# A graph layer and expert layer on one core: mask and row maximum in one VectorE step, layer-norm roots and normalising on GpSimd, and a reordered routing

## What was changed

In the graph half the masked product stays in PSUM. VectorE then does the addition of the negative mask, the negation and the running minimum of each graph with one `tensor_tensor_reduce` (four of 128 x 128 per group); the exponential takes its argument with scale -1. GpSimd loses the addition to the scores. It gains the layer-norm chain of three short operations (variance plus epsilon, negated mean, power of -0.5), and normalises each graph with one `tensor_scalar` that adds and multiplies, in place of two `tensor_tensor` passes over the group. ScalarE's guess and VectorE's Newton steps are gone. The relu writes its PSUM bank in place. In the routing the top two are taken from the scaled weights instead of from their exponentials, the load sum takes the unnormalised weights times the reciprocal, and the place tables are made before the gate weights. The first two graphs' weights are picked by ScalarE instead of VectorE, the products of the second bias stand behind the first hidden products, and the filler counts of the routing go from 4, 2, 1 to 1, 1, 0.

```diff
-WARM = (9, 11, 4, 2, 1, 1)
+WARM = (9, 11, 1, 1, 0)
...
             def normalise(dst, g, par, ln, ready):
 
-                def each(ap):
-                    return ap[:, par, ln * G:(ln + 1) * G].unsqueeze(2).broadcast_to([P, G, D])
-
-                nc.gpsimd.tensor_tensor(by_graph(dst), by_graph(group(x_res, g)), each(neg_mean),
-                                        ALU.add).then_inc(centred[ln], 1)
-                wait(pool, centred[ln], g + 1)
-                nc.gpsimd.tensor_tensor(by_graph(dst), by_graph(dst), each(rstd),
-                                        ALU.mult).then_inc(ready, 1)
+                for j in range(G):
+                    at = ln * G + j
+                    op = nc.gpsimd.tensor_scalar(dst[:, j * D:(j + 1) * D], graph(x_res, g * G + j),
+                                                 neg_mean[:, par, at:at + 1],
+                                                 rstd[:, par, at:at + 1], ALU.add, ALU.mult)
+                op.then_inc(ready, 1)
+
+            def norms(s):
+
+                par = s % 2
+                lo, hi = ln_columns(s)
+                pool.wait_ge(ln_mv_ready, s + 3)
+                wait(pool, xn_ready, min(s + 1, GROUPS))
+                wait(pool, xl_ready, s - 4)
+                nc.gpsimd.tensor_scalar(ln_var[:, par, lo:hi], mv[:, par, lo:hi, 1], LN_EPS, 1.0,
+                                        ALU.add, ALU.mult).then_inc(ln_var_ready, 1)
+                nc.gpsimd.tensor_scalar(neg_mean[:, par, lo:hi], mv[:, par, lo:hi, 0], -1.0, 1.0,
+                                        ALU.mult, ALU.mult)
+                pool.wait_ge(ln_var_ready, s + 3)
+                nc.gpsimd.tensor_tensor(rstd[:, par, lo:hi], ln_var[:, par, lo:hi],
+                                        neg_half[:, lo:hi], ALU.pow).then_inc(ln_ready, 1)
 
             def step(i, c):
                 s = 2 * i + c
-                g = s - 1
-                if live(g) and not is_last(g, GROUPS):
-                    wait(pool, scores_masked, g + 1)
-                    wait(pool, neg_mask_ready, g + 1)
-                    nc.gpsimd.tensor_tensor(score[:, :], score[:, :], neg_mask[:, :],
-                                            ALU.add).then_inc(score_ready, 1)
                 g = s + 1
                 if live(g):
                     wait(pool, ln_ready, g + 1)
                     wait(pool, xnT_in_psum, g - 1)
                     normalise(xn[:, (c + 1) % 2, :], g, (c + 1) % 2, 0, xn_ready)
-                if live(s):
-                    pool.wait_ge(adj_in[c % 2], 16 * (i + c // 2 + 1))
-                    wait(pool, score_ready, s)
+                g = s
+                if live(g):
+                    pool.wait_ge(adj_in[g % 2], 16 * (g // 2 + 1))
+                    wait(pool, max_ready, g - 1)
+                    nc.gpsimd.tensor_scalar(neg_mask[:, g % 2, :], adj_sb[:, g % 2, :], -1.0, NEG,
+                                            ALU.add, ALU.mult).then_inc(neg_mask_ready, 1)
+                if chained(s):
+                    norms(s)
                 g = s - 3
                 if live(g) and not is_last(g, GROUPS):
                     wait(pool, ln_ready, g + 6)
                     wait(pool, xlT_in_psum, g - 1)
                     wait(pool, xl_saved[(c + 1) % 2], 16 * (i + (c - 3) // 2))
                     normalise(xl[:, (c + 1) % 2, :], g, c % 2, 1, xl_ready)
-                g = s
-                if live(g):
-                    nc.gpsimd.tensor_scalar(neg_mask[:, :], adj_sb[:, c % 2, :], -1.0, NEG,
-                                            ALU.add, ALU.mult).then_inc(neg_mask_ready, 1)
-
-            run_steps(pool, step, -1, 6, 14, GROUPS + 3)
+
+            pool.wait_ge(const_ready, 3)
+            for s in range(-2, GROUPS + 3):
+                step(0, s)
...
...
                 for j in range(G):
                     last = nc.scalar.activation(
                         prob[:, j * P:(j + 1) * P], score[:, j * P:(j + 1) * P], ACT.Exp,
-                        bias=neg_max[:, par, j:j + 1], accum_out=den[:, par, j:j + 1])
+                        scale=-1.0, bias=neg_max[:, par, j:j + 1], accum_out=den[:, par, j:j + 1])
...
 
             def relu_y(g, par):
                 act.wait_ge(y_in_psum, g + 1)
                 act.wait_ge(rden_ready, g + 1)
-                wait(act, x1_ready, g)
                 for j in range(G):
-                    last = nc.scalar.activation(rel[:, j * D:(j + 1) * D],
+                    last = nc.scalar.activation(b_y[:, j * D:(j + 1) * D],
                                                 b_y[:, j * D:(j + 1) * D], ACT.Relu,
                                                 scale=rden[:, par, j:j + 1])
...
-                def guess_rstd():
-                    lo, hi = ln_columns(s)
-                    act.wait_ge(ln_chain, CHAIN1 * (s + 2) + 2)
-                    wait(act, ln_ready, s + 2)
-                    nc.scalar.activation(log_var[:, lo:hi], var_eps[:, lo:hi],
-                                         ACT.Ln).then_inc(log_ready, 1)
-                    act.wait_ge(log_ready, s + 3)
-                    nc.scalar.activation(rough[:, lo:hi], log_var[:, lo:hi], ACT.Exp,
-                                         scale=-0.5).then_inc(guess_ready, 1)
-
-                if is_last(s - 3, GROUPS):
-                    guess_rstd()
...
             act.wait_ge(route_dve, 2)
-            nc.scalar.activation(rt[:, 1, :], rt[:, 0, :], ACT.Exp, bias=r1[:, 0:1],
+            nc.scalar.activation(rt[:, 1, :], rt[:, 0, :], ACT.Exp, scale=-1.0, bias=r1[:, 0:1],
                                  accum_out=r1[:, 1:2]).then_inc(route_act, 1)
             keep_xlT(GROUPS - 1)
-            act.wait_ge(route_dve, 8)
+            act.wait_ge(route_dve, 10)
             nc.scalar.activation(rt[:, 5, :], rt[:, 4, :], ACT.Exp, bias=r1[:, 3:4],
                                  accum_out=r1[:, 4:5]).then_inc(route_act, 1)
-            act.wait_ge(route_dve, 12)
+            nc.scalar.activation(r1[:, 9:11], rt[:, 9, 0:TOP], ACT.Exp,
+                                 bias=r1[:, 3:4]).then_inc(route_act, 1)
+            act.wait_ge(route_dve, 14)
             nc.scalar.activation(r1[:, 7:8], r1[:, 6:7], ACT.Exp,
                                  scale=r1[:, 5:6]).then_inc(route_act, 1)
 
             nc.scalar.preload_act_table(ACT.Gelu)
+
+            act.wait_ge(experts_ready, 1)
+            act.wait_ge(w1_in, 16)
+            act.wait_ge(cols_ready, 2)
+            at = places(mybir.EngineType.Activation, w1_at, 0, FIRST, W1C)
+            for b in range(FIRST):
+                for k in range(TOP):
+                    op = nc.scalar.activation(w1_pick[:, b, k, :],
+                                              w1_sb[:, bass.ds(at[b * TOP + k], W1C)], ACT.Copy)
+                op.then_inc(first_picked, 1)
...
-                def refine(n):
-
-
-                    if not chained(s):
-                        return
-                    y, t, v = rough[:, lo:hi], newton_t[:, lo:hi], var_eps[:, lo:hi]
-                    if n == 0:
-                        dve.wait_ge(guess_ready, s + 3)
-                        nc.vector.tensor_tensor(t, y, y, ALU.mult).then_inc(ln_chain, 1)
-                    elif n == 1:
-                        dve.wait_ge(ln_chain, CHAIN1 * (s + 2) + 3)
-                        nc.vector.scalar_tensor_tensor(t, t, -0.5, v, ALU.mult,
-                                                       ALU.mult).then_inc(ln_chain, 1)
-                    else:
-                        dve.wait_ge(ln_chain, CHAIN1 * (s + 2) + 4)
-                        nc.vector.scalar_tensor_tensor(rstd[:, par, lo:hi], t, 1.5, y, ALU.add,
-                                                       ALU.mult).then_inc(ln_ready, 1)
-
...
-                def row_max(ready, count):
-                    wait(dve, prob_ready, s - 2)
-                    dve.wait_ge(ready, count)
-                    nc.vector.tensor_reduce(neg_max[:, odd, :], by_graph(score[:, :]), AX.X,
-                                            ALU.max, negate=True).then_inc(max_ready, 1)
+                def row_max(g):
+
+                    wait(dve, prob_ready, g)
+                    dve.wait_ge(scores_masked, g + 1)
+                    dve.wait_ge(neg_mask_ready, g + 1)
+                    for j in range(G):
+                        cut = slice(j * P, (j + 1) * P)
+                        op = nc.vector.tensor_tensor_reduce(
+                            score[:, cut], b_s[:, cut], neg_mask[:, g % 2, cut], -1.0, LARGEST,
+                            ALU.add, ALU.min, neg_max[:, g % 2, j:j + 1])
+                    op.then_inc(max_ready, 1)
 
                 def graph_layer_out(g):
                     dve.wait_ge(rel_ready, g + 1)
-                    nc.vector.tensor_tensor(group(x_res, g), group(x_res, g), rel[:, :],
+                    nc.vector.tensor_tensor(group(x_res, g), group(x_res, g), b_y[:, :],
```

(144 more changed lines are left out.)

## The computation

```python
# graph layer, on xn = layernorm(x)
v, q, k = relu(xn @ Wv + bv), relu(xn @ Wq + bq), relu(xn @ Wk + bk)
scores = einsum('bnh,bmh->bnm', q, k)
att = softmax(scores * mask - NEG * (1.0 - mask), axis=2)
x = x + relu(att @ v @ Wo + bo)
# expert layer, on xl = layernorm(x)
logits = mean(xl, axis=1) @ Wr + br
routing_weights = softmax(logits)
expected_loads = routing_weights.sum(axis=0) * (N / B)
scale = where(expected_loads > capacity, capacity / expected_loads, 1.0)
routing_weights = softmax(routing_weights * scale)
top_w, top_i = top_k(routing_weights, 2); top_w = softmax(top_w)
y = sum over the two experts of top_w * (gelu(xl @ W1 + b1) @ W2 + b2)
x = x + layernorm(y + xl) * gamma + beta
```

## Baseline

| what | before |
|---|---|
| time, median of 3 | 280.65 us (280.45 to 280.83) |
| the profiled execution's own time | 281.67 us |
| span of its profile | 279.5 us |
| busy PE / DVE / ACT / POOL | 255.4 / 239.6 / 182.5 / 159.6 us |
| granted TensorE clock, mean | 0.966 of full |
| granted clock at 146 to 150, 150 to 154, 154 to 158, 158 to 162 us | 0.50, 0.83, 0.60, 0.98 |
| transposes of xl on the chain of waits | start at 67.94, 83.44 and 98.94 us, two steps apart each time |
| TensorE in the stretch 162 to 279 us | 108.63 of 117.00 us busy |

### One profiled run, no edit

The page is one execution under the profiler, slowest core; times in us unless marked ns, Lnnn a source line. Parts: engine busy times, 40 slices in busy tenths (PEclk is TensorE's granted clock), DMA queues, the critical chain, the costliest instruction groups (busy, mean ns, idle before and its releaser), DMA issues.

```text
span 279.5 us, 6588 instructions
## 1 busy us (share of the span) xinstructions
PE 255.4 (91%) x1784; PEld 214.3 (77%) x1784; DVE 239.6 (86%) x880; ACT 182.5 (65%) x593; POOL 159.6 (57%) x170
## 2 busy tenths in 40 slices
PE   8689999999999999998869999999999999999970
PEld 6257766766666666676756999999999999999970
DVE  3667999999999999878965247899999999999996
ACT  2358888888888888888322466666666666666630
POOL 4656499777787778863410035555555555555552
PEclk9899999999999999999986799999999999999996
DMA  7721424324142222248010576677786776876212
GB/s 206 195 62 43 131 75 133 96 68 123 41 148 75 77 76 76 77 140 238 38 76 27 171 246 208 206 230 238 223 240 208 233 229 205 251 214 224 80 40 75
DMA packets 50313, 40.13 MB, mean 144 GB/s; under 512 B 3675, under 2 KB 45750, under 8 KB 50278
## 3 DMA queue, kind: packets, MB, share of 16 engines
q1 hardware_dynamic: 48128, 35.83, 40.7%
q10 hardware_dynamic: 2054, 3.68, 5.0%
q0 software_dynamic: 96, 0.20, 0.2%
HBM read 14.90 MB, written 4.23 MB: 68 GB/s over the span
## 4 chain that ended last, share of the span: by engine, by line
PE 54%; DVE 20%; POOL 9%; issue 7%; ACT 6%; DMA 3%; DVEq 0%; POOLq 0%; ACTq 0%
PE bank_q L1051 5%; PE bank_k L1051 5%; PE bank_p L1051 5%; PE bank_s L1062 5%; PE bank_y L1051 5%; PE bank_v L1062 5%; PE bank_w L1062 5%; PE bank_t L1062 4%; DVE var_eps L701 3%; POOL xl L379 3%; DMA x_res<-in_x 3%; ACT prob L468 3%; PE bank_y L926 2%; POOL xl L382 2%; PE bank_q L972 2%
## 5 line engine op out<-in xcount | busy, mean ns | idle before, releaser
L856 DVE SCALAR_TENSOR_TENSOR xl_res<-xl_res,mv,gamma_bc 128x128 f32<-128x128 f32 x64 | 34.8, 547 | 0.0
L429 POOL TENSOR_SCALAR z_var<-mv 128x4 f32<-128x4 f32 (+1 forms) x17 | 3.3, 195 | 53.0 <-DVE mv L849 52.9
L418 POOL TENSOR_TENSOR xl_res<-xl_res,b2bc 128x512 f32<-128x512 f32 x15 | 19.6, 1303 | 21.2 <-DMA b2bc<-bias_scratch 21.2
L379 POOL TENSOR_TENSOR xl<-x_res,neg_mean 128x512 f32<-128x512 f32 x15 | 19.1, 1272 | 21.1 <-issue 11.6
L566 ACT ACTIVATE hT<-bank_q,w_pick 128x128 f32<-128x128 f32 x64 | 18.3, 368 | 16.2 <-PE bank_q L1051 16.2
L866 DVE SCALAR_TENSOR_TENSOR x_res<-xl_res,rstd,x_res 128x128 f32<-128x128 f32 x64 | 28.1, 478 | 0.0
L468 ACT ACTIVATE prob<-score,neg_max 128x128 f32<-128x128 f32 x64 | 25.0, 414 | 1.2 <-DVE neg_max L645 1.2
L391 POOL TENSOR_TENSOR score<-score,neg_mask 128x512 f32<-128x512 f32 x15 | 19.0, 1269 | 10.5 <-DVE score L665 8.8
L566 ACT ACTIVATE hT<-bank_y,w_pick 128x128 f32<-128x128 f32 x64 | 18.3, 368 | 10.3 <-PE bank_y L1051 10.3
L566 ACT ACTIVATE hT<-bank_k,w_pick 128x128 f32<-128x128 f32 x64 | 18.3, 368 | 10.2 <-PE bank_k L1051 10.2
L566 ACT ACTIVATE hT<-bank_p,w_pick 128x128 f32<-128x128 f32 x64 | 18.3, 369 | 9.7 <-PE bank_p L1051 9.7
(11 more groups left out here) (131 smaller groups left out, 762.4 us busy)
## 6 DMA issues: line engine op xcount, KB each, us to landing
w_pick<-w_sb SPq DMA_DIRECT2D x124, 129.0 KB, 2.6
x_res<-in_x SPq DMA_DIRECT2D x16, 256.0 KB, 3.2
adj_sb<-in_adj SPq DMA_DIRECT2D x16, 256.0 KB, 3.3
xl_res<-xl SPq DMA_DIRECT2D x16, 256.0 KB, 2.4
out<-x_res SPq DMA_DIRECT2D x15, 256.0 KB, 3.2
b2bc<-bias_scratch ACTq DMA_DIRECT2D x14, 256.0 KB, 3.7
w_sb<-in_L_ffn_W SPq DMA_DIRECT2D x1, 1024.0 KB, 6.0
b2bc<-bias_scratch SPq DMA_DIRECT2D x1, 256.0 KB, 3.9
```

The source lines that it names most:

```text
L379: nc.gpsimd.tensor_tensor(by_graph(dst), by_graph(group(x_res, g)), each(neg_mean), ALU.add).then_inc(centred[ln], 1)
L418: nc.gpsimd.tensor_tensor(group(xl_res, g), group(xl_res, g), b2bc[:, g % ROWS, :], ALU.add).then_inc(res_ready, 1)
L856: vec.scalar_tensor_tensor(graph(xl_res, b), graph(xl_res, b), mv[:, g % 2, j, 0:1], gamma_bc[:, :], ALU.subtract, ALU.mult).then_inc(z_sc ...
```

## Timing with the edit

Run time went down by 2.8%.

| what | before | after |
|---|---|---|
| time, median of five | 280.65 us (278.91 to 281.33) | 272.05 us (271.84 to 273.24) |
| the profiled execution's own time | 281.67 us | 273.24 us |
| ratio, 95% interval | | 0.9719 (0.9678 to 0.9761) |
| span of the profiled execution | 279.5 us | 271.4 us |
| busy PE / DVE / ACT / POOL | 255.4 / 239.6 / 182.5 / 159.6 us | 250.2 / 205.4 / 178.4 / 162.4 us |

A forecast was written before the change was run, and what follows sets the result against it. TensorE was taken to set the graph half's step, apart from a 0.50 us wait for GpSimd, and to limit the expert half. Gains 5.5 + 2.5 + 2 + 2 = 12 us, less 1, gave 269.5 us; range 266 to 274.5.

The forecast's parts named there:

- the steps: Middle of graph half: step falls from 7.75 to 7.25 us as GpSimd's xl comes earlier; 5 to 6 us.
- the start: Start of graph half: score addition no longer delays the next normalising, first normalising loses a pass; 2 to 3 us.
- the drain: End of graph half: VectorE's few-column root operations and one 128 x 512 addition fall away; about 2 us.
- routing and expert start: Less filler, shorter chain, earlier place tables and picks, against about 1 us lost to the clock; net 2 us.
- new waits: Whole kernel: 1 us taken off the summed gain for waits that replace those removed.
- The other term: Start of graph half: the first normalising loses a pass of about 1 us.
- Less filler ahead of the place products: Routing: eight filler pieces stand between the place products and their ready input; less filler gives 1 us.
- the shorter chain: Routing: no exponential ahead of the top two and two small operations fewer; another 1.2 us.
- The third term: Routing: earlier place tables and picks give about 1 us before the first hidden products.
- the clock's loss: Expert start: less filler leaves more expert products at the lower clock level; about 1 us lost.
- The way to a slower end: Graph half: four reducing VectorE operations take 0.7 us each, not about 0.3; step 8.2 us, 283 us; slower chance 0.04.

The follow-up runs named there:

- the fused mask alone, ordered well: Kernel before with only the fused mask and row maximum, GpSimd making the negative mask ahead of the xl normalising: 277.25 us, ratio 0.9896.

## Review

### Why the prediction was right in direction and size, and which steps failed

**The main cause of the gain.** The time fell from 280.65 to 272.05 us because the graph half's step fell from 7.75 to 7.15 us and its start and drain shortened by 1.0 and 2.2 us. The routing kept none of its gain. The new graph half alone, with the routing of before, took 268.85 us against 280.29 us for the kernel before beside it, so it is worth more than the whole gain. The forecast of 269.5 us and the range of 266 to 274.5 us hold the time (280.65 less the forecast's 11 us is 269.65; the rest is rounding). By terms the forecast was 5.5 us for the steps, 2.5 for the start, 2 for the drain, 2 for routing and expert start, less 1 for new waits. The two profiled executions show 5.5, 1.0, 2.25 and -0.7, in all 8.1 us. So the time lies in the range, but the steps behind it do not all stand.

**The steps: the size held, in part by luck, and the reason was half of it.** The prediction said that GpSimd's load makes xl, the normalised input of the expert layer, late by 0.50 us per step, that taking an addition and a pass off it would leave 7.25 us, and that ten to twelve steps gain this. Each step gained 0.60 us, to 7.15, but only eight steps before were 7.75 us long (between transposes of xl at 44.67 and 106.69 us); the last three took 7.1 to 7.2 us already. The two errors nearly cancel. That TensorE and ScalarE set the step afterwards was right: the chain of waits after holds nothing else.

But GpSimd's load hardly moved: 24.99 us over four steps before, 24.42 after, as the roots cost it 1.65 us of a step. GpSimd released TensorE last, but was itself waiting (1.11 us, until just after VectorE had written a root), and VectorE was busy for 30.53 of 31.01 us. That row was to be looked at before naming the culprit. VectorE was that full because two operations of eight columns, the variance plus epsilon and the square of the guessed root, took 1.22 and 0.95 us. Each ended together with the GpSimd operation beside it, the addition to the scores and the second pass over xn, the input of the attention. In the kernel with the fused mask alone, where neither GpSimd operation stood beside them, they took 0.15 and 0.16 us. Both stretched operations lie on the chain of waits before, the addition to the scores does not; so as far as the chain shows, its cost came by way of VectorE. No run separated that from the time it takes on GpSimd.

The Trainium skill, page "SBUF — State Buffer", section "Who interferes with whom", says that VectorE and GpSimd share a pair of SBUF ports as an exclusive lock, that VectorE operations with two SBUF inputs contend with a GpSimd operation that reads SBUF, as do those in a two-port mode, and that the one issued first holds up the other. Most rows agree. With the fused mask alone the residual addition, both inputs in SBUF, began inside a GpSimd pass and took 1.26 us. Before, the same addition began 0.3 us ahead of a GpSimd pass; it took 0.68 us and the pass 1.28 instead of 1.04. One row does not fit so simply: with only the roots and normalising moved, this addition took 0.69 us although GpSimd's power of 1.65 us ran beside it. That the ports are the reason was not tried apart.

**No single part gives the step.** With the roots and normalising alone moved to GpSimd the step grew to 7.88 us and the kernel took 278.02 us: GpSimd was busy for 28.97 of 31.01 us. With the fused mask alone, ordered well, it took 277.25 us with a step of 7.42 us. All of the new graph half together has a step of 7.15 us: GpSimd gives up the addition and has room for the roots, and VectorE gives up the roots. The third part, the relu that stays in PSUM, was never run alone; what share of the last 0.27 us it has is open.

**The start: 1.0 us against 2 to 3 forecast, and the size stays open.** Both profiled executions had a low clock at the start (0.50 at 12 to 14 us), and there the transposes of the third normalised input came 1.0 us earlier. In another execution of the whole change, with no low clock at 11 to 15 us, they began at 17.63 us instead of 19.61: 0.3 us of this 2.0 was there before the clock, at the transposes of the first input, and 1.7 us came in the q, k and v products, which took 2.9 us instead of 4.5. The one profiled execution of the kernel before has the low clock, so the gain at full clock is not known. The reason given, that the addition to the scores holds up the next normalising, fits the chain: before, it passed through that addition; after, the start waits for TensorE. The other term, a pass of about 1 us less in the first normalising, was mis-sized: four pieces take 1.75 us against 2.1 for two passes, and ahead of them the power of four columns takes 1.04 us.

**The drain: right.** Forecast 2, measured 2.2 us. The roots and normalising alone gave 1.5 us of it, the fused mask alone 0.6.

**The routing up to the first hidden products: right as a number, one term by luck.** Forecast 1 + 1.2 + 1 us, measured 3.3 us. Less filler ahead of the place products gave 1.0 us and the shorter chain 0.9. The third term, earlier place tables and picks, gave nothing: between the place products and the first hidden products 1.3 us fell away, but the products of the second bias, which moved from there to behind the first hidden products, had taken 1.4 us (152.95 to 154.39 us). That was moved and not gained.

**The clock: the step that failed.** The prediction put the clock's loss at 1 us and the routing's net gain at 2; the net was -0.7 us. The clock was low for 8.6 us of the expert half instead of 3.4; at half speed 5.2 us more of it cost 2.6 us. With the old fillers put back into the whole change the kernel took 269.64 us, against 272.05 and, repeated, 272.15 us: the fewer fillers cost about 2.5 us by the medians, though they free the place products 1.3 us earlier. Two profiled executions show less, 1.4 us from the last xl to the end (137.8 against 139.2 us). The profiled execution before also hides some of the loss. Its second low stretch, from 154.8 to 158.2 us, did not come in any of the four other kernels with the old routing and fillers: there the first expert products of graph 2 began 14.6 to 15.3 us behind the last xl, against 16.3 us in the profile before and 16.2 with the whole change. The Trainium skill, page "TensorE: Matmul & The Clock Gate", section "HAM oscillation — how this bites in real kernels", says that idle gaps between bursts re-throttle TensorE and that the bursts after them start at the low clock. The rows agree in that the clock fell at 137.3 us, among the scattered short products of the routing, and the first expert products ran at 0.50; the longest idle time of TensorE there was 1.51 us.

**The routing as a whole gives nothing.** The new routing with the old fillers (269.64 us, interval 0.9594 to 0.9677) and the old routing with the new graph half (268.85 us, 0.9573 to 0.9646) cannot be told apart. From the last xl to the end both need 137.7 to 137.8 us. The new routing has its first hidden products 1.6 us earlier behind the last xl, but 1.4 us of this are the bias products that only moved. At the products of graph 2 its lead is 0.35 us, and longer waits for picked weights behind them (1.4 against 1.1 us) use that up.

**The way to a slower end** did not come: the four reducing operations follow each other at 0.21 us, 0.9 us in all, not 0.7 us each.

### What to carry to other kernels

A wait names the last link, not the limit: look at the busy share of every engine in that stretch and at what the named engine waited for, and suspect a VectorE operation of a few columns that ends together with the GpSimd operation beside it. Before thinning filler products, ask which products will run at the low clock afterwards; here the old filler counts delayed the chain by 1.3 us and still made the kernel about 2.5 us faster by the medians. Read such a stage in more than one profiled execution: the one before had a low stretch among its expert products that four kernels with the same routing did not have. An engine that is given more work may be paid for by another part of the same change, so measure the parts alone and together.

### What was not expected of the hardware

- The clock did not come back while TensorE was nearly busy at the low level: from 142.4 to 151.0 us its weight loads had three gaps of 0.22 to 0.33 us and the clock stayed at 0.50; with the old fillers it was back at 138.0 us, while the filler pieces that began at 134.96 us still ran.
- GpSimd's power took 1.02 to 1.04 us for 128 x 4 and 1.65 us for 128 x 8 elements, its two-scalar operation of 128 x 128 0.45 us.
- VectorE's fused add, scale and minimum reads PSUM and writes SBUF at one 128 x 128 piece per 0.21 us, its accumulator read included in the rhythm.
- The start of the kernel had the clock down around 11 to 15 us in some executions and not in others of the same kernel (0.50 to 0.77 in one of the whole change, 1.00 throughout in another). In the q, k and v products that was worth 1.7 us. What made the difference is open.
